# Keys, values and queries of a cross-attention as one stage, with values quantised on GpSimd during the scores

## The diff under test

- Self-attention also loads the first block of the context and the key half of the weights before it ends, and takes the statistics of the first four tiles of x for the next layer norm.
- Keys, values and queries are one stage. The queries use the banks and buffers of the keys and values, x is normalised by GpSimd, and the four other tiles of statistics are taken between the first tiles of keys. The first product of the keys begins with the passes over the high weights. The largest values of the last four tiles are taken in quarters between the queries.
- In the scores, GpSimd quantises the values in three passes for each head, and TensorE waits for each head in the first tile. P is kept as int16 and read by the product as float16 (its bits are n x 2^-24), so that the output is multiplied by 2^24, and ScalarE copies pairs of int16 as int32. The exponential's table is asked for at the start of the stage.

The core of the diff (the rest of it takes the two old functions away and passes the arguments on):

```diff
             load_x(4, slice(6, TT))
+            sp.dma_start(raw0[:, :, :], ctxT_dram.rearrange("(k p) n -> p k n", p=P)[:, :, 0:BLOCK_TILES * P])\
+              .then_inc(raw0_in, 16)
             sp.wait_ge(made_ok, 4)
             sp.dma_start(slots_dram.rearrange("(u p) c -> p u c", p=P),
                          zero[:, :].unsqueeze(1).broadcast_to([P, RUNS, C])).then_inc(slots_zero, 16)
 
+            wkv = wkv_dram.rearrange("(k p) n -> p k n", p=P)
+            sp.wait_ge(wo_lo_ok, CK)
+            sp.dma_start(wkv_part(stage, 0), wkv[:, :, 0:C]).then_inc(wkv_in[0], 16)
             sp.wait_ge(av_ok, B * HG * BT)
-            wkv = wkv_dram.rearrange("(k p) n -> p k n", p=P)
-            for m in range(2):
-                sp.dma_start(wkv_place(stage)[:, :, m * C:(m + 1) * C], wkv[:, :, m * C:(m + 1) * C]).then_inc(wkv_in[m], 16)
+            sp.dma_start(wkv_part(stage, 1), wkv[:, :, C:2 * C]).then_inc(wkv_in[1], 16)
...
             for n in range(BT):
                 add_out(n)
+            v_.wait_ge(out_read, BT)
+            for t in range(BT):
+                link(nc.vector.bn_stats(stats[:, t % 2, :], x_res[:, t, :]))
+                link(nc.vector.bn_aggr(mv_out[:, t, :], stats[:, t % 2, :]))
...
+def wkv_part(stage, m):
+    rows = KT - (m + 1) * CK
+    return stage[:, rows:rows + CK, :]
...
+def keys_values_queries(nc, ctxT_dram, raw0, raw0_in, wkv_in, wq_dram, wq_in, wq_views, bkv_dram, bq_dram, w_hi, w_lo, k_parts,
+                        v_raw, v_step, v_rstep, x_res, mv, rstd, q_int, q_step, q_nstep, minus_half, ident, ident_bf):
+    scale = float(D) ** -0.5
+    wq_raw, wq_hi, wq_lo = wq_views
...
+            load(1, 1)
+            sp.dma_start(bias[:, :], bkv_dram.partition_broadcast(P)).then_inc(b_in, 16)
+            sp.dma_start(wq_raw[:, :, :], wq_dram.rearrange("(k p) n -> p k n", p=P)).then_inc(wq_in, 16)
+            with sp.Fori(1, TURNS) as i:
+                for slot in range(BLOCKS):
+
+                    sp.wait_ge(clo_ok, (i - 1) * LOOP_TILES + (slot + 1) * BLOCK_TILES)
+                    load(i * BLOCKS + slot, slot)
+            sp.wait_ge(clo_ok, KT)
+            sp.dma_start(bias_q, bq_dram.partition_broadcast(P)).then_inc(bq_in, 16)
...
+            def low_context(t, n):
+                pool.wait_ge(chi_ok, n + 1)
+                nc.gpsimd.tensor_tensor(c_lo[:, t % 2, :, :], raw_tile(t), c_hi[:, t % 2, :, :].bitcast(F32),
+                                        ALU.subtract).then_inc(clo_ok, 1)
+
+            def key_rests(u, n):
+
+                pool.wait_ge(kint_ok, n + 1)
+                if at_least(n, 1):
+                    pool.wait_ge(rest_ok, n)
+                nc.gpsimd.tensor_tensor(kq[:, :, :], kint[:, u, :, :], per_head(step[:, u, :]), ALU.mult).then_inc(kq_ok, 1)
+                pool.wait_ge(hi_ok, n + 1)
+                if at_least(n, 2):
+                    pool.wait_ge(lo_ok, n - 1)
+                nc.gpsimd.tensor_tensor(rest[:, u, :, :], kq[:, :, :], parts[:, u, :, 0, :], ALU.subtract).then_inc(rest_ok, 1)
+
+            def norm(c):
+                if c >= 2:
+                    pool.wait_ge(zT_ok, c - 1)
+                nc.gpsimd.tensor_scalar(z[:, c % 2, :], x_res[:, c, :], rstd[:, c:c + 1], shift[:, c:c + 1],
+                                        ALU.mult, ALU.add).then_inc(z_ok, 1)
+
+            def step_of(t, n, turn):
+                low_context(t, n)
+                if there(n - 2, KT):
+                    key_rests(t % 2, n - 2)
             tiles(pool, step_of)
+            pool.wait_ge(ve_ok, 2)
+            nc.gpsimd.tensor_tensor(rstd[:, :], ve[:, :], minus_half[:, 0:TT], ALU.pow).then_inc(rstd_ok, 1)
+            pool.wait_ge(rstd_ok, 1)
+            nc.gpsimd.tensor_tensor(shift[:, :], nmean[:, :], rstd[:, :], ALU.mult).then_inc(rstd_ok, 1)
+            pool.wait_ge(rstd_ok, 2)
+            norm(0)
+            key_rests(0, KT - 2)
+            norm(1)
+            key_rests(1, KT - 1)
+            for c in range(2, TT):
+                norm(c)
+            pool.wait_ge(top_ok, TURNS)
+            nc.gpsimd.partition_all_reduce(v_step[:, :], own_top[:, :], P, ABSMAX).then_inc(all_top, 1)
...
+            def high_weights(m, ks):
+                act.wait_ge(wkv_in[m], 16)
+                nc.scalar.copy(w_hi[:, ks, m * C:(m + 1) * C], wkv_part(v_raw, m)[:, ks, :]).then_inc(whi_ok, 1)
...
+            def high_z(c):
+                act.wait_ge(zT_ok, c + 1)
+                if c < 2:
+                    act.wait_ge(v_ok, KT - 1 + c)
+                else:
+                    act.wait_ge(pq_ok, c - 1)
+                nc.scalar.copy(c_hi[:, c % 2, :, :], row_halves(vb[c % 2][:, :], CK)).then_inc(zhi_ok, 1)
+
+            def triple(c):
+                act.wait_ge(q1_ok, c + 1)
+                act.wait_ge(tr_ok, KT + c - 1)
+                nc.scalar.copy(parts[:, c % 2, :, :, :], q1[:, c % 2, :, :].unsqueeze(2).broadcast_to([P, H, 3, D]))\
+                    .then_inc(q3_ok, 1)
+
+            def keep_queries(c):
+                act.wait_ge(tr_ok, KT + c + 1)
+                nc.scalar.copy(q_int[0:3 * D, c, :, :], tr[c % 2][:, :, :]).then_inc(tr_read, 1)
...
+            high_context(0, 0, 0)
+            high_weights(0, slice(0, 2))
+            high_weights(0, slice(2, 4))
+            high_weights(1, slice(0, 4))
+            high_context(1, 1, 0)
             tiles(act, step_of)
+            keep_keys(0, KT - 4)
+            high_keys(0, KT - 2)
+            high_z(0)
+            middle_keys(0, KT - 2)
+            high_z(1)
+            keep_keys(1, KT - 3)
+            high_keys(1, KT - 1)
+            middle_keys(1, KT - 1)
+            high_z(2)
+            keep_keys(0, KT - 2)
+            triple(0)
+            high_z(3)
+            keep_keys(1, KT - 1)
+            triple(1)
+            for c in range(2, TT):
+                if c + 2 < TT:
+                    high_z(c + 2)
+                keep_queries(c - 2)
+                triple(c)
+            keep_queries(TT - 2)
+            keep_queries(TT - 1)
...
+            def statistics(n, done):
+                nc.vector.bn_stats(stats[:, :], x_res[:, n, :]).then_inc(chain, 1)
+                v_.wait_ge(chain, done + 1)
+                nc.vector.bn_aggr(mv[:, n, :], stats[:, :]).then_inc(chain, 1)
+                v_.wait_ge(chain, done + 2)
...
+                if isinstance(n, int) and n < LOOP_TILES:
+                    statistics(BT + n, 2 * n)
+                elif isinstance(n, int) and n == LAST:
+                    nc.vector.tensor_scalar(ve[:, :], mv[:, :, 1], LN_EPS, None, ALU.add).then_inc(ve_ok, 1)
+                    nc.vector.tensor_scalar(nmean[:, :], mv[:, :, 0], -1.0, None, ALU.mult).then_inc(ve_ok, 1)
...
+            low_weights(0, slice(0, 2), 1)
+            low_weights(0, slice(2, 4), 2)
+            low_weights(1, slice(0, 4), 3)
+            v_.wait_ge(b_in, 16)
+            tiles(v_, step_of)
+            low_z(0)
+            low_z(1)
+            v_.wait_ge(bq_in, 16)
+            quantise_queries(0)
+            low_keys(1, KT - 1)
+            low_z(2)
+            for c in range(1, TT):
+                quantise_queries(c)
+                if c + 2 < TT:
+                    low_z(c + 2)
+                if c <= HG:
+                    if c == 1:
+                        v_.wait_ge(vf_ok, KT)
+                        v_.wait_ge(top_ok, TURNS - 1)
+                    largest_of_turn(turn_top, LAST, slice((c - 1) * P, c * P), turn_ok)
+                if c == HG:
+                    keep_largest(TURNS - 1, TURNS - 2 + HG)
+            v_.wait_ge(all_top, 1)
+            nc.vector.tensor_scalar(v_step[:, :], v_step[:, :], 1.0 / QMAX, Q_FLOOR, ALU.mult, ALU.max).then_inc(all_top, 1)
+            v_.wait_ge(all_top, 2)
+            v_.wait_ge(zT_ok, TT)
+            nc.vector.reciprocal(v_rstep, v_step[:, :]).then_inc(all_top, 1)
+            v_.wait_ge(all_top, 3)
...
+            def first_keys():
+                pe.wait_ge(chi_ok, 1)
+                for j, (a, w) in enumerate(((c_hi, w_hi), (c_lo, w_hi), (c_hi, w_lo))):
+                    if j == 1:
+                        pe.wait_ge(clo_ok, 1)
+                    for k in range(CK):
+                        if j != 1 and k % 2 == 0:
+                            pe.wait_ge((whi_ok, None, wlo_ok)[j], k // 2 + 1)
+                        ins = nc.tensor.matmul(kb[0][:, :], a[:, 0, k, :], w[:, k, 0:C],
+                                               start=(k == 0 and j == 0), stop=(k == CK - 1 and j == 2))
+                ins.then_inc(k_ok, 1)
...
+            def turn_z(c):
+                pe.wait_ge(z_ok, c + 1)
+                if c < 2:
+                    pe.wait_ge(vf_ok, KT - 1 + c)
+                else:
+                    pe.wait_ge(zlo_ok, c - 1)
+                for k in range(CK):
+                    ins = nc.tensor.transpose(vb[c % 2][:, k * P:(k + 1) * P], z[:, c % 2, k * P:(k + 1) * P], ident[:, :])
```

(182 more changed lines are left out.)

362 lines of the change are left out of this document (116 added, 246 removed).

## The computation

```python
x = x + self_attention(layernorm(x))
n = layernorm(x)
q = heads(n @ Wq + bq) / sqrt(32)              # 16 x 1024 x 32
k, v = heads(context @ Wkv + bkv)              # 16 x 2048 x 32
q = fq_sym(q, axis=-1); k = fq_sym(k, axis=-1) # step = max|.| / 127 of each row and head
v = fq_sym(v, axis=2)                          # step = max|.| / 127 of each column over all 2048 rows
attn = fq_unsigned(softmax(q @ k.T), axis=-1)  # step = max / 255 of each row
x = x + (attn @ v) @ Wp + bp
x = x + experts(layernorm(x))
```

## Where the time went without the edit

| | before |
|---|---|
| median of 3 runs | 1241.23 us (1237.27 to 1243.06) |
| the profiled execution's own time | 1237.78 us |
| its span in the profile | 1236.1 us |
| busy: PE / DVE / ACT / POOL | 81% / 69% / 57% / 20% |

### Profiler output for the unedited kernel

How to read it: one execution, slowest core, us unless ns; L and a number is a source line. 1 busy time by engine, 2 the same in 40 slices (tenths; PEclk the granted TensorE clock), 3 DMA queues, 4 the chain that set the end, 5 groups by cost and what they waited for, 6 DMA issues and landing times. The chain is left out here.

```text
span 1236.1 us, 21867 instructions
## 1 busy us (share of the span) xinstructions
PE 1003.9 (81%) x8049; PEld 682.7 (55%) x8049; DVE 852.8 (69%) x1409; ACT 700.4 (57%) x1039; POOL 243.6 (20%) x216
## 2 busy tenths in 40 slices
PE   4888996999457777777777777777779989999998
PEld 3745744888345444444444444444557765556566
DVE  6857546999687899999999999999661521111126
ACT  3453362455426899999999999999223202212221
POOL 1134063556250200000000000000533610000014
PEclk9999998999678799999999999999779989999999
DMA  8200004110000000000000000000040395131215
GB/s 320 96 1 1 1 2 154 51 34 17 9 0 13 31 1 2 1 0 0 0 0 0 0 0 0 0 0 0 1 151 27 135 379 230 60 116 64 69 56 182
DMA packets 24854, 68.14 MB, mean 55 GB/s; under 512 B 2722, under 2 KB 6818, under 8 KB 23778
## 3 DMA queue, kind: packets, MB, share of 16 engines
q1 hardware_dynamic: 20114, 52.48, 11.3%
q0 software_dynamic: 4400, 14.42, 3.7%
q10 hardware_dynamic: 288, 0.52, 0.1%
HBM read 49.07 MB, written 18.35 MB: 55 GB/s over the span
## 5 line engine op out<-in xcount | busy, mean ns | idle before, releaser
L1313 DVE TENSOR_REDUCE cs_top<-cs_s_b 128x1 f32<-128x512 f32 x256 | 164.8, 685 | 16.7 <-PE cs_s_b L1342 7.6
L1350 PE MATMUL cs_tp<-ident,cs_p_int 128*128 128x128 f16 x2048 | 158.4, 221 | 7.5 <-ACT cs_pT L1293 2.8
L1287 ACT ACTIVATE cs_p_int<-cs_s_b,cs_bias,cs_step_now 128x1024 int16<-128x1024 f32 x128 | 154.1, 1204 | 11.6 <-DVE cs_bias L1320 5.3
L1301 DVE TENSOR_REDUCE cs_top<-cs_s_a 128x1 f32<-128x1024 f32 x128 | 155.5, 1215 | 7.2 <-PE cs_s_a L1342 7.2
L1350 PEld LDWEIGHTS cs_tp<-ident,cs_p_int 128*128 128x128 f16 x2048 | 122.1, 98 | 60.3 <-issue 45.6
L1342 PE MATMUL cs_s_b<-k_parts,q_int 96*128 96x512 bf16 x256 | 79.0, 391 | 93.4 <-ACT cs_p_int L1287 93.1
L1287 ACT ACTIVATE cs_p_int<-cs_s_a,cs_bias,cs_step_now 128x1024 int16<-128x1024 f32 x128 | 152.8, 1194 | 0.0
L1293 ACT CAST cs_pT<-cs_tp 128x1024 bf16<-128x1024 int16 x128 | 129.5, 1012 | 3.3 <-PE cs_tp L1350 2.7
L2159 PE MATMUL ff_h<-ff_experts,ff_zgT 128*128 x368 | 115.1, 467 | 1.0 <-ACT ff_zgT L1798 0.9
L1446 POOL TENSOR_TENSOR co_o<-co_o,v_step 128x512 f32<-128x512 f32 x8 | 10.7, 1331 | 467.6 <-DVE co_o L1468 467.6
L1342 PE MATMUL cs_s_a<-k_parts,q_int 96*128 96x512 bf16 x256 | 79.4, 393 | 22.9 <-ACT cs_p_int L1287 18.7
(11 more groups left out here) (278 smaller groups left out, 2099.0 us busy)
## 6 DMA issues: line engine op xcount, KB each, us to landing
ff_experts<-in_experts_dram SPq DMA_DIRECT2D x8, 2176.0 KB, 14.6
slots<-sa_zero SPq DMA_DIRECT2D x1, 5888.0 KB, 25.8
ff_zg<-slots POOLq DMA_DIRECT2D x23, 256.0 KB, 2.9
run_y<-ff_yv SPq DMA_DIRECT2D x23, 256.0 KB, 2.0
ff_raw<-in_weights_dram SPq DMA_DIRECT2D x6, 768.0 KB, 5.8
ck_raw<-in_ctxT_dram SPq DMA_DIRECT2D x8, 512.0 KB, 3.3
stage<-in_cwkv_dram SPq DMA_DIRECT2D x2, 1024.0 KB, 6.8
out_dram<-x_res SPq DMA_DIRECT2D x8, 256.0 KB, 2.0
```

Source lines behind the costliest of these rows:

```text
L1287: nc.scalar.activation(p_int[:, u, half * HALF:(half + 1) * HALF], s[:, :], ACT.Exp, bias=bias[:, u:u + 1], scale=step_now[:, h:h + 1], ac ...
L1301: nc.vector.tensor_reduce(top[:, u, 0:1], s_a[u][:, :], AX_X, ALU.max).then_inc(max_ok, 1)
L1313: nc.vector.tensor_reduce(top[:, u, 1 + c:2 + c], s_b[:, c * 512:(c + 1) * 512], AX_X, ALU.max).then_inc(max_ok, 1)
L1350: ins = nc.tensor.transpose(tp[:, k, :], p_int[:, u, key:key + P].bitcast(F16), ident16[:, :])
```

## A guess before measuring

Seams between three stages drain the pipeline, and in the scores ScalarE and VectorE are both nearly full at 3.6 us a unit. Terms -6 - 30 - 11 + 5 = -42 give 1199 us, range 1184 to 1216.

## On the chip

Change in run time: -3.2%.

The changed kernel takes 1200.03 us (median of 4 runs, 1198.91 to 1201.9) against 1239.38 us before: a ratio of 0.968, 95% interval 0.965 to 0.971, 39 us faster. The forecast was 1199 us.

The account below looks back on a forecast made before the run.

Parts of the forecast that it names:

- The first term: Seam between self-attention and keys: early weights and context and moved statistics save 6 of 14.6 us.
- the second: Between keys and scores: 30 us less, 25 at the second seam and 5 at the exit and from the value quantisation.
- the last two: In the scores: 11 us less by ScalarE's packed copy, and 5 us more by GpSimd's passes.
- Second seam: Keys to queries: overlapping z, queries and last keys saves 25 of the 28.5 us that the transposes of z idled.
- The value quantisation: Leaves VectorE in the queries; together with the exit seam before the first maximum it saves 5 us.
- ScalarE's packed copy: Scores: copy of P falls from 1012 to 600 ns; 11 us of VectorE's idle time, about 15 over 128 units, return.
- GpSimd in the scores: Three passes a head, 3 x 1.24 = 3.7 us, about one unit: just in time, +5 us by interference with VectorE.

## Looking back

### Why the prediction was right in its total, and which steps were not

It forecast 1199 us with four terms: 6 us less at the seam between self-attention and keys, 30 less between keys and scores, 11 less in the scores by a faster ScalarE, and 5 more there by GpSimd. The kernel took 1200 us. The first term came out in size, the second only as a sum of parts that did not, and the last two were both too large and partly cancelled.

**The main cause is the stretch between the last tile of keys and the first maximum of the scores.** It fell from 88.6 to 54.3 us (311.50 to 400.11 before, 305.74 to 360.01 after): 34 of the 38 us between the two profiled executions. (A kf is the float32 sum of a product and its bias, VectorE's first step on each tile.) Two things did it. The seam itself, from the last kf of the keys to the first of the queries, fell from 32.0 to 9.8 us, because the stages overlap and serial work has left it. The eight tiles of queries fell from 49.4 to 37.6 us, because GpSimd and VectorE no longer quantise the values there.

- **First seam, 6 us forecast, 7.4 measured** (14.6 to 7.2 us). The mechanism as forecast: weights and context are there early, and the statistics have gone. How much each of the two gave was not separated.
- **Second seam, 25 us forecast for the waiting transposes of z, 22 measured.** The prediction read TensorE's 28.5 us of waiting for z as lying nearly all at this seam and took it for overlap. That reading is wrong: 13.4 us of it lay there (7.5 and 5.8), and 11.9 us inside the first tile of queries, where GpSimd held up VectorE; with the values alone moved, the waiting fell from 28.5 to 15.7 us while the seam stayed at 31.8. So the nearness of 25 and 22 is partly luck. With only the overlap undone (queries held until the last keys were copied out) the seam was 19.7 us and the kernel 9.3 us slower, so overlap gave 9.9 us. In the kernel with separate stages and the values moved, an earlier bias load and the value reciprocals behind the queries together shortened the seam by 6.5 us (31.8 to 25.4) without any overlap. The last 5.7 us between 25.4 and 19.7 were not isolated; the maxima of the last four tiles (3.7 and 0.7 us of VectorE) and the conversion of the query weights (2.4 us of VectorE) stand in the seam before and not after. TensorE's clock is in it too: in the kernel before the first ten products of the queries took 4.4 us (338.46 to 342.86) and not the 2.3 us of ten at full rate, and the granted clock was 0.63 over the seam against 1.00 after.
- **The value quantisation was mis-sized: it and the exit of the stage together were to give 5 us, and the queries shrank by 14.7 us (49.4 to 34.7) when it alone was moved into the scores**, with the whole kernel 14.1 us faster. The prediction counted VectorE's own pass (7.6 us busy in eight tiles) at a part, and overlooked that GpSimd's eight passes of 2.5 us, all in the time of the first tile, also held up VectorE's operations there: 16 elements took 2.15 and 2.26 us where they take 0.17 alone, and five operations together lost 10.0 us. The first tile took 14.9 us before and 4.3 us with the values moved. The Trainium skill has a rule for this in "SBUF — State Buffer", section "Who interferes with whom": GpSimd and VectorE share one pair of ports as an exclusive lock, taken by copies and scalar operations in a two-port mode and, against a GpSimd operation that reads, by operations with two inputs in SBUF, and reductions never take it. The trace agrees: the reduction in front of them kept its 0.69 us, and two scalar operations and the product of two SBUF tiles behind it took 2.15 to 2.56 us. In the changed kernel the queries took 37.6 and 36.0 us in two executions, and not 34.7; quarters of the maxima (4 x 1.06 us) stand between them, which no run here separates.
- **A cost that the sum left out: the keys stage grew by 4.9 us** (92.2 to 97.0). Four tiles' statistics (0.68 and 0.18 us each, some 3.6 us with their gaps) and the low parts of the query weights (2 x 1.2 us) went into a stretch in which VectorE was busy 96% before. They are more than the 4.9 us, and no run took them out again, so this is the likely cause and not a shown one. Work that leaves a seam for a stage whose bound engine has to do it is not free. It hid the underestimate above: 22.2 + 11.7 + 0.4 - 4.9 = 29.4 us, and 30 were forecast.
- **ScalarE's packed copy: 11 us forecast, 4 to 5 measured.** The copy itself came out (585 ns, 600 forecast, from 1012). With the copy unpacked the scores took 472.7 us, with it packed 467.9 and 468.4. The step that failed is that most of VectorE's idle time before the maxima would come back. VectorE already filled the unit: while nothing is late a unit takes 3.54 us in both kernels (425.48 to 429.02 before, 380.14 to 383.68 after). Most of ScalarE's freed 54 us turned into a wait for VectorE's bias, 40.3 us in 300 of the 468 us.
- **GpSimd in the scores: 5 us forecast, about 1.4 measured** (473.5 against 472.1 us, with the values alone moved; 467.9 and 468.4 in two executions of one kernel show the scatter). A head costs 1.26 + 0.62 + 0.62 us and some gaps, 2.6 us and not 3.7: the estimate took all three passes for the dear one with two tensors. The sixteen heads were done in 42 us (365.77 to 407.89), ahead of TensorE, which never waited for one. VectorE's operations kept their times while GpSimd worked: the maxima 684 and 1216 ns against 685 and 1215 later, the bias 214 ns both times. By the Trainium skill's page "SBUF — State Buffer", section "Who interferes with whom", reductions never take the shared ports on this chip. The trace agrees for these maxima.
- **What stays open:** self-attention was 3.3 us shorter than before, but took 201.5 and 204.6 us in two executions of the same kernel, so that is scatter. The part behind the scores has the same operations in both kernels and was 6.4 us longer (363.9 to 370.4). Most of that lies in the one execution with 363.9 us: two other kernels with separate stages took 367.3 and 367.4 us there, and four executions of kernels with the merged stage 368.0, 368.0, 370.4 and 370.4. Over the last 18 us of the span the granted clock was 1.00 in the profiled execution of the kernel before and 0.84 to 0.87 in the six others. What is left, 0.6 to 3 us more with the merged stage, may be scatter or a cost of the change; no run decides it.

The forecast of the total was good partly by luck: 1.4 us too little for the first seam, 3 too much for the second, 7 too little for the values and the exit, 6 to 7 too much for ScalarE, a cost 4 us too high for GpSimd, and 4.9 us of cost in the keys left out. The terms summed to 42 us from a median of 1241; the medians in the end were 1239 and 1200, 39 us apart.

### What to carry to other kernels

Cut a stage boundary into the work that must be serial and the work that only stands there: here two small items, a load issued after the boundary and 3.8 us of reciprocals ahead of the second tile, cost 6.5 us without any overlap, two thirds of what overlapping the stages gave (9.9). Before GpSimd is given elementwise work, look at which operations VectorE runs meanwhile and where they read: beside operations from SBUF to SBUF it held VectorE up for 10 us, beside maxima from PSUM the three passes for each head cost the whole stage about 1.4 us. Where two engines both look full, look for the one whose work no faster partner shortens: 0.43 us less of ScalarE in each unit gave some 0.03 to 0.04 us of the unit's time. Before a wait is priced as a seam, see in the timeline where its pieces lie: 11.9 of the 28.5 us lay in the stage behind.

### What the runs showed of the hardware

- A GpSimd pass over 512 float32 elements took 1.26 us with two tensor inputs, and 0.62 us with one tensor and two constants.
- Beside back-to-back GpSimd passes of 2.5 us with two tensor inputs, VectorE's scalar operation on 16 elements a partition took up to 2.26 us and not 0.17, and a product of two SBUF tiles 2.56 and not 0.69; a reduction in the same stretch took its usual 0.69.
- ScalarE copied 1024 int16 elements of PSUM in 1013 ns and the same bytes as 512 int32 in 585 ns.
- When the seam was drained, TensorE idled 3.0, 0.9 and 2.8 us in 11 us, and its products then started 0.43 us apart for about 4 us, until the full rate of 0.23 us came back. The granted clock was 0.65 as a mean over that seam, a mixture of its two levels of 1.2 and 2.4 GHz, and 1.00 from 305.7 to 315.5 us in the changed kernel, where TensorE was busy 7.5 of 9.8 us. Nine products at 0.43 and not 0.23 us are some 1.8 of the 9.9 us that the overlap gave.
